# The loop over 128 experts written out, with more places for weights, rows and results

**Trace summary.** One profiled execution on the slowest core, in us unless ns is written; L12 is line 12 of the kernel. 1 busy time (PEld: TensorE's weight loads), 2 busy tenths in 40 slices (PEclk: granted clock), 3 DMA queues, 4 the chain that ended last, 5 costly groups with the idle time before them and its releaser, 6 DMA issues.

```text
span 1349.5 us, 14614 instructions
## 1 busy us (share of the span) xinstructions
PE 1000.4 (74%) x4574; PEld 512.9 (38%) x4575; DVE 781.1 (58%) x1340; ACT 477.1 (35%) x826; POOL 167.0 (12%) x218
## 2 busy tenths in 40 slices
PE   7998988889888888864665439996399885057880
PEld 2323333343323432232224316664166664023340
DVE  4703699956998679974993402222455775412224
ACT  1074346533565246635223213332124433011120
POOL 1000000000000000000000142222000111634451
PEclk9799989989799898996886569998599997578895
DMA  2099213201131012302325722112610000058957
GB/s 91 14 322 289 74 34 126 73 0 74 54 124 55 15 59 83 115 18 74 125 90 217 304 69 67 46 57 63 254 59 0 10 5 3 25 199 321 338 182 230
DMA packets 70454, 147.08 MB, mean 109 GB/s; under 512 B 10839, under 2 KB 55054, under 8 KB 66432
## 3 DMA queue, kind: packets, MB, share of 16 engines
q1 hardware_dynamic: 62912, 138.68, 29.6%
q0 software_dynamic: 7488, 7.70, 1.8%
HBM read 115.46 MB, written 43.69 MB: 118 GB/s over the span
## 4 chain that ended last, share of the span: by engine, by line
PE 34%; DVE 29%; issue 18%; POOL 6%; ACT 6%; DMA 5%; SPq 1%; POOLq 1%; DVEq 0%; ACTq 0%
DVE hst L1472 11%; PE ps L575 6%; DVE hC L1480 5%; PE ps L553 5%; DMA ys_dram<-yo,dest 3%; PE ps L894 3%; DVE mxn L1419 2%; PE ps L663 2%; PE ps L685 2%; PE ps L1011 2%; POOL ys_dram L1362 2%; PE ps L963 2%; PE ps L676 1%; POOL ys_dram L1405 1%; PE ps L563 1%
## 5 line engine op out<-in xcount | busy, mean ns | idle before, releaser
L685 PE MATMUL ps<-hC,ident 128*128 128x512 f32 (+1 forms) x384 | 156.7, 548 | 71.6 <-DVE hC L1480 71.6
L1419 DVE TENSOR_REDUCE mxn<-ps 128x2 f32<-128x1024 f32 x128 | 151.2, 1220 | 69.9 <-PE ps L575 69.1
L1472 DVE TENSOR_TENSOR_SCAN hst<-dA,dBu 128x1180 f32<-128x1180 f32 x64 | 166.9, 2607 | 0.5
L1100 ACT ACTIVATE Ph<-ps 128x1024 f32<-128x1024 f32 x128 | 124.1, 1021 | 92.3 <-PE ps L663 92.3
L685 PEld LDWEIGHTS ps<-hC,ident 128*128 128x128 f32 x384 | 72.4, 202 | 184.8 <-DVE hC L1480 115.0
L575 PE MATMUL ps<-Kh,Qh 32*128 32x512 f32 x512 | 108.3, 676 | 16.2 <-DVE mxn L1419 13.8
L1011 PE MATMUL ps<-ring,xgT 128*64 128x256 f32 x512 | 79.6, 438 | 22.8 <-DVE yo L1897 22.8
L663 PE MATMUL ps<-Qh,Kh 32*128 32x512 f32 x512 | 90.6, 687 | 4.7 <-ACT Ph L1100 4.7
L1347 POOL COPY xa<-home 128x20 f32<-128x20 f32 x1 | 0.2, 218 | 720.5 <-DMA home<-in_home 720.5
L1463 DVE TENSOR_TENSOR dBu<-dtu,bc 128x1180 f32<-128x1180 f32 x64 | 87.8, 1377 | 0.8 <-DMA bc<-bc_dram 0.8
L1480 DVE TENSOR_TENSOR hC<-hst,bc 128x1180 f32<-128x1180 f32 x64 | 86.7, 1361 | 0.0
(11 more groups left out here) (247 smaller groups left out, 1440.9 us busy)
## 6 DMA issues: line engine op xcount, KB each, us to landing
bc<-bc_dram SPq DMA_DIRECT2D x64, 590.0 KB, 3.7
ring<-in_we SPq DMA_DIRECT2D x16, 2048.0 KB, 9.3
W<-in_w SPq DMA_DIRECT2D x14, 1024.0 KB, 18.4
xs_dram<-zeros SPq DMA_DIRECT2D x1, 8224.0 KB, 44.3
xg<-xs_dram SPq DMA_DIRECT2D x16, 514.0 KB, 4.6
yg<-ys_dram SPq DMA_DIRECT2D x12, 640.0 KB, 7.9
ys_dram<-zeros SPq DMA_DIRECT2D x1, 5120.0 KB, 48.3
xs_dram<-zeros SPq DMA_DIRECT2D x1, 4112.0 KB, 19.0
```

Source lines behind the costliest of these rows:

```text
L685: m = nc.tensor.matmul(tail[:, lo:hi], ident[:, :], state[:, lo:hi], start=False, stop=(n == NS - 1), skip_group_check=True)
L1100: nc.scalar.activation(Ph[:, n % 2, 2 * g:2 * g + 2, :], ps[:, 2 * g:2 * g + 2, :], ACT.Exp, scale=float(HD) ** -0.5).then_inc(act_p, 1)
L1419: nc.vector.tensor_reduce(slots32(mxn[:, hg % 2, i, :])[:, 2 * g:2 * g + 2, HD], ps[:, 2 * g:2 * g + 2, :], AX.X, ALU.max, negate=True).th ...
L1472: nc.vector.tensor_tensor_scan(hst[:, k % 2, :, :].rearrange("p c t -> p (c t)"), dA[:, k % 2, :, :].rearrange("p c t -> p (c t)"), dBu[:, ...
```

**Timings so far.**

| what | before |
|---|---|
| time, median of 3 (lowest to highest) | 1356.85 us (1353.3 to 1358.2) |
| the profiled execution: time / span | 1351.5 us / 1349.5 us |
| granted TensorE clock, mean of the span | 0.865 |
| PE busy / DVE busy / ACT busy / POOL busy, of the span | 74% / 58% / 35% / 12% |
| 128-expert loop: first to last product | 1192.0 to 1315.5 us |
| PE busy in 1200 to 1220 us, clock, DMA share | 15.49 us, 0.83, 0.85 |
| PE busy in 1260 to 1280 us, clock, DMA share | 14.14 us, 0.88, 0.96 |

**Task.**

```python
x = _layernorm(h)                      # h: (4, 589, 256), 2356 tokens; E = 128 experts, C = 64 rows each
xt = x.reshape(-1, d)
logits = xt @ wg
gates = softmax(logits)
e1 = argmax(gates); e2 = argmax of logits without e1
g1, g2 = gates of e1 and e2, divided by their sum
loc1, loc2 = position of the token among those of its expert (second choices behind the first)
v1, v2 = loc1 < C, loc2 < C
idx1, idx2 = e1 * C + min(loc1, C - 1), e2 * C + min(loc2, C - 1)
buf = jnp.zeros((E * C, d))
buf = buf.at[idx1].add(xt * v1[:, None])
buf = buf.at[idx2].add(xt * v2[:, None])
yb = jnp.einsum('ecd,edf->ecf', buf.reshape(E, C, d), we).reshape(E * C, d)
y = (g1 * v1)[:, None] * yb[idx1] + (g2 * v2)[:, None] * yb[idx2]
h = h + y
```

**Change tried.** The loop is written out in all streams. Weights have 6 places (48 experts) instead of 4; the fifth is loaded with the first four during the causal attention, the sixth when that attention's last sums are done. Row buffers hold 4 groups (16 pairs) instead of 2, result buffers 3 groups (12 pairs) instead of 2, the product banks in PSUM are 4 instead of 2. Every pair has its own column for addresses, computed before the wait for the stores. Each pair's store is issued as soon as its result is copied. Semaphores of the earlier routed layer are used again, with offsets; two buffers of that layer are given back early.

```diff
@@ -29,6 +29,8 @@
     NE2, CAP = 128, 64
     NP2 = NE2 // 2
     RING, LOAD = 32, 8
+    PLACES, XG, YG = RING // LOAD + 2, 4, 3
+    NGR = NE2 // LOAD
     GP = LOAD // 2
     DW = D + 1
...
-        xab = sb("xab", [P, TG, D])
-        xaT = sb("xaT", [P, TG, KC, P])
...
+        xab = lb("xab", [P, TG, D])
+        xaT = lb("xaT", [P, TG, KC, P])
...
@@ -206,8 +207,9 @@
         den = tb("den", [P, G])
         rowf = tb("rowf", [P, G])
         to5 = tb("to5", [P, 2, G], U32)
-        dest5 = tb("dest5", [P, 2, GP], U32)
+        dest5 = tb("dest5", [P, NP2], U32)
         xa5 = tb("xa5", [P, G, DW])
+        ring4 = tb("ring4", [P, LOAD, KC, D])
         turn4 = ExitStack()
...
+        yo5 = tb("yo5", [P, YG, GP, D])
+        xg5 = tb("xg5", [P, XG, GP, DW])
         xgT5 = tb("xgT5", [P, 2, KC, P])
+        ring5 = tb("ring5", [P, LOAD, KC, D])
         last.close()
 
...
@@ -388,6 +389,15 @@
             return ap.rearrange("p (h r) -> p h r", r=HR)
 
         tail = ps[:, 5:8, :].rearrange("p b s -> p (b s)")
+
+        def tile5_loads(u, n):
+            return 16 * len(range(u, MT, XB)) + 16 * n
+
+        def rows5_stored(u, n):
+            return 16 * len(range(u, MT, XB)) + 16 * GP * n
+
+        def weights_of(k):
+            return (ring4, ring5)[k - RING // LOAD][:, :, :, :] if k >= RING // LOAD else ring[:, LOAD * k:LOAD * (k + 1), :, :]
 
         def pieces(lo, hi):
             cuts = [lo] + [x for x in (S, 2 * S) if lo < x < hi] + [hi]
...
@@ -488,39 +498,34 @@
                               (iota5[:, :], "iota5")):
                 q.dma_start(dst, A[name]).then_inc(last_in, 16)
             q.dma_start(bv4[:, :], bias_rows("bv4")).then_inc(last_in, 16)
-            for k in range(RING // LOAD):
-                q.dma_start(ring[:, LOAD * k:LOAD * (k + 1), :, :], A["we"][:, LOAD * k:LOAD * (k + 1)]).then_inc(ring_in[k], 16)
+            def weights_load(g):
+                q.dma_start(weights_of(g % PLACES), A["we"][:, LOAD * g:LOAD * (g + 1)]).then_inc(ring_in[g % PLACES], 16)
+            for g in range(PLACES - 1):
+                weights_load(g)
             q.wait_ge(dve_h4, G)
+            weights_load(PLACES - 1)
             q.wait_ge(zero_out, 64)
             q.wait_ge(rows5_out[0][0], 16 * NT * (NB - 1))
             q.wait_ge(rows5_out[0][1], 16 * NT)
             q.wait_ge(rows5_out[1][0], 16 * G)
 
-            def group_load(g, u):
-
-                q.dma_start(xg5[:, u, :, :], xs5_dram[bass.ds(g * GP * P, GP * P), :].rearrange("(m p) d -> p m d", p=P)).then_inc(tile5_in[u], 16)
-
-            def lap_of_ring(lap, last_lap):
-
-                for k in range(RING // LOAD):
-                    g = lap * (RING // LOAD) + k
-                    if not (last_lap and k >= RING // LOAD - 2):
-                        q.wait_ge(pe_xg5, GP * (g + 1))
-                        q.wait_ge(dve_dest5, g + 1)
-                        group_load(g + 2, k % 2)
-                    if not last_lap:
-                        q.wait_ge(pe_y5, GP * (g + 1))
-                        q.dma_start(ring[:, LOAD * k:LOAD * (k + 1), :, :],
-                                    A["we"][:, bass.ds((lap + 1) * RING + LOAD * k, LOAD)]).then_inc(ring_in[k], 16)
-            group_load(0, 0)
-            group_load(1, 1)
-            with q.Fori(0, NE2 // RING - 1) as lap:
-                lap_of_ring(lap, False)
-            lap_of_ring(NE2 // RING - 1, True)
+            def group_load(g):
+                q.dma_start(xg5[:, g % XG, :, :],
+                            xs5_dram[g * GP * P:(g + 1) * GP * P, :].rearrange("(m p) d -> p m d", p=P)).then_inc(tile_in[g % XG], 16)
+            for g in range(XG):
+                group_load(g)
+            for g in range(NGR):
+                if g + XG < NGR:
+                    q.wait_ge(pe_xg5, GP * (g + 1))
+                    q.wait_ge(dve_dest5, g + 1)
+                    group_load(g + XG)
+                if g + PLACES < NGR:
+                    q.wait_ge(pe_y5, GP * (g + 1))
+                    weights_load(g + PLACES)
 
             q.wait_ge(pe_y5, NP2)
-            q.wait_ge(y5_out[0], 8 * NP2)
-            q.wait_ge(y5_out[1], 8 * NP2)
+            for u in range(YG):
+                q.wait_ge(yo_out[u], rows5_stored(u, len(range(u, NGR, YG))))
             for b in range(NB):
                 for k in range(2):
                     q.dma_start(yg5[:, k, NT * b:NT * (b + 1), :],
...
@@ -993,42 +998,33 @@
                 pe.wait_ge(dve_hsum, NB)
                 nc.tensor.matmul(ps[:, 7, 0:NE2], tri5[:, 1, :], hsum[:, 0, :], start=True, stop=True).then_inc(pe_count5, 1)
 
-                def turn(j, u, place, first):
-
-                    if not first:
+                def turn(j):
+                    g, m = j // GP, j % GP
+                    if m == 0:
+                        pe.wait_ge(tile_in[g % XG], tile5_loads(g % XG, g // XG + 1))
+                    if j >= 2:
                         pe.wait_ge(act_xg5, j - 1)
                     for c in range(KC):
-                        m = nc.tensor.transpose(ps[:, u, P * c:P * (c + 1)], xg5[:, place // GP, place % GP, P * c:P * (c + 1)], ident[:, :])
-                    m.then_inc(pe_xg5, 1)
-
-                def multiply(j, u, place, first):
-
+                        t = nc.tensor.transpose(ps[:, j % 2, P * c:P * (c + 1)], xg5[:, g % XG, m, P * c:P * (c + 1)], ident[:, :])
+                    t.then_inc(pe_xg5, 1)
+
+                def multiply(j):
+                    g, m = j // GP, j % GP
+                    if m == 0:
+                        pe.wait_ge(ring_in[g % PLACES], 16 * (g // PLACES + 1))
                     pe.wait_ge(act_xg5, j + 1)
-                    if not first:
-                        pe.wait_ge(dve_y5, j - 1)
+                    if j >= 4:
+                        pe.wait_ge(dve_y5, j - 3)
                     for c in range(KC):
                         for k in range(2):
-                            m = nc.tensor.matmul(ps[CAP * k:CAP * (k + 1), 2 + u, 0:D], xgT5[:, u, c, CAP * k:CAP * (k + 1)],
-                                                 ring[:, place + k, c, :], start=(c == 0), stop=(c == KC - 1))
-                    m.then_inc(pe_y5, 1)
-
-                def lap_of_ring(lap, first_lap, last_lap):
-                    for k in range(RING // LOAD):
-                        pe.wait_ge(ring_in[k], 16 * lap + 16)
-                        for m in range(GP):
-                            j = lap * (RING // 2) + k * GP + m
-                            if not (last_lap and k == RING // LOAD - 1 and m == GP - 1):
-                                if m == GP - 1:
-
-                                    pe.wait_ge(tile5_in[(k + 1) % 2], 32 * lap + 16 * ((k + 1) // 2) + 16)
-                                turn(j + 1, (m + 1) % 2, (k * GP + m + 1) % (2 * GP), first_lap and k == 0 and m == 0)
-                            multiply(j, m % 2, LOAD * k + 2 * m, first_lap and k == 0 and m < 2)
-                pe.wait_ge(tile5_in[0], 16)
-                turn(0, 0, 0, True)
-                lap_of_ring(0, True, False)
-                with pe.Fori(1, NE2 // RING - 1) as lap:
-                    lap_of_ring(lap, False, False)
-                lap_of_ring(NE2 // RING - 1, False, True)
+                            t = nc.tensor.matmul(ps[CAP * k:CAP * (k + 1), 2 + j % 4, 0:D], xgT5[:, j % 2, c, CAP * k:CAP * (k + 1)],
+                                                 weights_of(g % PLACES)[:, 2 * m + k, c, :], start=(c == 0), stop=(c == KC - 1))
+                    t.then_inc(pe_y5, 1)
+                turn(0)
+                for j in range(NP2):
+                    if j + 1 < NP2:
+                        turn(j + 1)
+                    multiply(j)
 
             front(0, None)
             back(0, None)
...
@@ -1299,16 +1295,11 @@
                 act.wait_ge(dve_ex5, 1)
                 nc.scalar.activation(w5[:, :, :], w5[:, :, :], ACT.Exp).then_inc(act_ex, 1)
 
-                def turned(j, u, first):
+                for j in range(NP2):
                     act.wait_ge(pe_xg5, j + 1)
-                    if not first:
+                    if j >= 2:
                         act.wait_ge(pe_y5, j - 1)
-                    nc.scalar.activation(xgT5[:, u, :, :], ps[:, u, 0:D].rearrange("p (c t) -> p c t", c=KC), ACT.Copy).then_inc(act_xg5, 1)
-                turned(0, 0, True)
-                turned(1, 1, True)
-                with act.Fori(1, NP2 // 2) as i:
-                    turned(2 * i, 0, False)
-                    turned(2 * i + 1, 1, False)
+                    nc.scalar.activation(xgT5[:, j % 2, :, :], ps[:, j % 2, 0:D].rearrange("p (c t) -> p c t", c=KC), ACT.Copy).then_inc(act_xg5, 1)
 
             act.wait_ge(bqk_in, 16)
             act.wait_ge(pool_init, 6)
...
@@ -1395,18 +1386,12 @@
                 scatter(b, 1)
 
 
-            def results(g, u):
-                pool.wait_ge(dve_dest5, g + 1)
-                pool.wait_ge(dve_y5, GP * (g + 1))
```

(49 more changed lines are left out.)

**Forecast.** The loop was to run to the slower of TensorE (93 us) and DMA (about 86 us), plus 8 us friction: minus 22 us; with the tail's minus 4, minus 26 us, giving 1331 us, range 1321 to 1346 (8 in 10).

**After the run.** The edit saved 2.3% of the run time.

The changed kernel takes 1323.74 us (median of 4, 1319.37 to 1326.44) beside 1357.53 us for the one before in the same comparison: ratio 0.9765, 95% interval 0.9732 to 0.9798, so 33.8 us less. The 1331 us that were forecast lie above it, and the range from 1321 to 1346 us holds it.

The account below looks back on a forecast made before the run.

Parts of the forecast that it names:

- What holds the loop: Expert loop: TensorE idles 4.5 us each time until VectorE, waiting for four stores, empties a product bank; next product takes 1.98 us.
- TensorE's limit: Expert loop: 64 pairs at 1.39 us need 89 us, plus some 4 us for a slow start, 93 us.
- a slow start: Start of the expert loop on TensorE: some 4 us added to the 89 us for 64 pairs.
- The DMA limit: Expert loop: hardware queue 92 us, software queue 5 us, less 11.5 us for weights loaded ahead; about 86 us remain.
- The 8 us of friction: Expert loop: some 8 us added because both limits are near each other; products span about 101 us instead of 123.5.
- The tail: End of the kernel: one store instead of four follows the last copy, three steps of about 1.27 us, minus 4 us.
- Earlier weight loads at no cost: Ahead of the expert loop: the earlier weight loads fall where DMA is nearly idle and cost nothing.
- The way to the other side: Expert loop: instruction fetches through busy DMA engines stall 64 pairs 0.6 us each, 38 us, ending near 1369 us; slower: 0.04.

**Why the prediction was right, and where its size was off.**

The main cause of the 33.8 us is that the landing of the result stores no longer holds the loop. Before, VectorE could not copy a group's results until the four stores of the group two before had landed; TensorE sat idle for 2.5 to 4.6 us each time, 22.8 us in six pauses, and came back with slow products (the granted clock over the loop was 0.87, and 0.98 after the change). With the result path alone put back (2 result groups, stores by group, 2 product banks, address after the wait) the kernel took 1350.67 us instead of 1323.74; with that path alone new, on the sizes of before, it took 1339.90 instead of 1362.24. Its worth is 22 us alone and 27 us beside the other parts, because without more row groups the next wait takes some of it back. On top of the result path, 4 row groups brought the time from 1339.90 to 1327.93 us and 6 weight places to 1323.74. Which part of the result path matters most (third result group, early sending, four product banks, early address) stays open: with the stores alone grouped again the kernel took 1326.38 us, with two result groups alone 1330.11, and banks and address were not put back alone.

Point by point:

- What holds the loop. The prediction read the cycle of landing, copy and slow product from the chain of waits. Right: with the result path back, five such pauses with 20.3 us in all stand in the trace, and in the changed kernel none that VectorE ends. The prediction put every pause at 4.5 us; the six before were 3.8 us on the mean, and the product behind took 1.29 to 1.98 us.
- TensorE's limit. It was put at 89 us plus 4 us for a slow start, 93 us. The products span 93.3 us, of which 3.7 are pauses for rows, so without them the pace and the start took 89.6, and the limit was 3.4 us too high. That the whole span comes out at the limit alone is luck. The slow start cost 2.0 us and not 4: the first pairs follow each other after 2.53 and 2.24 us, the later ones after 1.38. And 64 pairs have 63 such steps between them, which is 87 us. In the windows the granted clock is 0.55 (near the 1.2 GHz level, half of 2.4) from 1199.8 to 1204.6 us, after 36 us without matmuls, and 1.00 up to 1266:

```profile
1199.80:1204.60 4.80, 4.76 (x20) 2.13 (x20) 0.66 (x2) 0.70 (x2) 0.97 (x1) 0.55 0.59 190
1204.60:1266.00 61.40, 61.40 (x447) 30.59 (x448) 21.42 (x56) 17.25 (x45) 42.23 (x44) 1.00 1.00 383
```

This is the rule of the Trainium skill, page "TensorE: Matmul & The Clock Gate", Part 1, that the clock has these two levels and "the default state is throttled, and activity releases the throttle". The trace agrees.
- The DMA limit. It was put at 86 us, after taking 4.2 MB of weights out of the loop. The two queues were busy for 84.6 us. Right.
- The 8 us of friction between the two limits, and with them the products at 101 us. This is the step that missed: the pauses above TensorE's own pace came to 3.7 us. With TensorE's limit 3.4 us lower than put, that makes 93.3 us instead of 101, and the loop gives 30.2 us instead of 22. The friction was a guess; in the runs it went with the depth of the buffers. The products of the same loop with 2 row groups and 4 weight places spanned 106.4 us, with 4 row groups 98.3, and with 6 weight places too 93.3. So the row groups, which the prediction didn't name, took out 8.1 us. The two weight places took out 5.0 us; they also take two loads out of the loop, which the prediction counted in its DMA limit.
- The tail. One store instead of four behind the last copy was put at 4 us. Measured 3.7 us, and 3.6 when the stores alone were grouped again. Right.
- Earlier weight loads at no cost. With the two places taken away the kernel was no faster (1327.93 us). No cost showed.
- The way to the other side, stalls of written-out streams of 0.6 us a pair, 38 us. The kernel that was only written out took 1362.24 us, ratio 1.0042 (1.0013 to 1.0071). A cost of some us is likely, one of 38 us is excluded; whether instruction fetches are behind it was not shown.

Summed by the forecast's own terms: 22 and 4 us were forecast, 30.2 and 3.7 measured.

**What to carry to other kernels.**

When a buffer waits for a transfer to land, count its slack in time: here before the change the stores on the chain of waits landed 5.7 to 7.3 us after their issue, four stores in a row added 3.8 us, and five pairs of 1.39 us did not cover that. When one wait is taken away, look for the next one on the same loop before summing up: with the result path alone new TensorE waited 12.0 us for rows, and only the deeper row and weight buffers brought the loop to its 93 us. An estimate "maximum of two limits plus friction" needs a reason for the friction; here its size went with how far ahead the loads were issued.

**What the runs showed of the hardware.**

- A load's time to landing is no constant of its size. The same 514 KB of rows landed in a median of 4.6 us before and 11.5 us after, when weight loads took 15.5 us instead of 9.1 and so more of them were in flight on SyncE's queue. With all six weight places and four row groups, but TensorE pausing for results, it was 5.4 us at a DMA share of 0.69. No run separates the loads ahead in the same queue from the full DMA engines. The Trainium skill, page "DMA: Bandwidth & Descriptors", section "Queues, rings and completion order", says that each DMA engine takes the descriptors of a ring in their order. The landing times are compatible with that, and no run here tests it.
- Over 61.4 us of the changed loop (1204.6 to 1266.0) the DMA engines moved 383 GB/s at a share of 1.00. The same page, section "Where 436 GB/s comes from", gives about 358 GB/s of HBM for one core, a stack's 716 GB/s divided by two cores, as what binds between HBM and on-chip memory. The measured figure of this kernel on one core is above it, and the measurement decides.
- Whether a pause costs more than itself differs with the pause: with the new result path alone, the product behind a pause of 2.76 us took 1.98 us and the next one too (granted clock 0.83 in those 20 us), while behind pauses of 1.84 and 1.28 us products took 1.08 us (granted clock 1.00).
- Issuing a load can hold the issuing engine. In the changed loop the issue of a 2048 KB weight load took SyncE 0.35 us at first and up to 5.91 us once the DMA engines had been full for a while (timeline, start and length):

```profile
1207.12 0.35 SPq L502 DMA_DIRECT2D ring<-in_we  x1
...
1240.31 1.18 SPq L502 DMA_DIRECT2D ring<-in_we  x1
...
1245.84 2.42 SPq L502 DMA_DIRECT2D ring<-in_we  x1
...
1251.38 4.09 SPq L502 DMA_DIRECT2D ring<-in_we  x1
...
1256.91 5.91 SPq L502 DMA_DIRECT2D ring<-in_we  x1
```

With the result path put back, where the DMA share over the loop was 0.69, every such issue took 0.35 us. A row load that stood behind the last of these issues was issued only at 1262.92 us, and landed 18.48 us later.
